# A decoder layer on one core: x loaded first, gate logits and decays among the first head's projections, similarity products in step 1, top-k two steps later

**Profiler page.** The page is one execution under the profiler, slowest core; times in us unless marked ns, Lnnn a source line. Parts: engine busy times, 40 slices in busy tenths (PEclk is TensorE's granted clock), DMA queues, the critical chain, the costliest instruction groups (busy, mean ns, idle before and its releaser), DMA issues.

```text
span 996.6 us, 16682 instructions
## 1 busy us (share of the span) xinstructions
PE 858.3 (86%) x5818; PEld 602.2 (60%) x5819; DVE 533.6 (54%) x1233; ACT 388.7 (39%) x834; POOL 338.0 (34%) x646
## 2 busy tenths in 40 slices
PE   6586869999999999999999966841899999999993
PEld 3434447676666776766867844641666667666662
DVE  1368756887877878868878731357431111111113
ACT  2353735555555546644565411102222222222220
POOL 0004754746458257455473580000050000000005
PEclk9998969999999999999999995995699999999997
DMA  7301113102120130031011101019428011111104
GB/s 208 110 0 33 37 22 76 21 8 69 23 63 14 23 75 14 10 75 22 13 33 22 38 1 27 1 57 372 159 74 287 26 32 32 32 32 32 32 17 127
DMA packets 100627, 58.46 MB, mean 59 GB/s; under 512 B 62088, under 2 KB 95952, under 8 KB 100560
## 3 DMA queue, kind: packets, MB, share of 16 engines
q1 hardware_dynamic: 99024, 53.38, 19.7%
q0 software_dynamic: 1536, 4.20, 1.4%
HBM read 43.00 MB, written 14.55 MB: 58 GB/s over the span
## 4 chain that ended last, share of the span: by engine, by line
PE 70%; DVE 8%; POOL 6%; ACT 6%; issue 5%; DMA 4%; SPq 1%; POOLq 0%; ACTq 0%; DVEq 0%
PE bank L1478 15%; PE bank L523 11%; PE bank L1524 8%; PE bank L531 3%; PE bank L653 3%; POOL inv L1223 2%; DVE y L936 2%; POOL term L1220 2%; PE bank L580 2%; PE bank L638 2%; PE bank L676 2%; PE bank L657 2%; PE bank L652 2%; PE bank L1509 2%; PE bank L537 2%
## 5 line engine op out<-in xcount | busy, mean ns | idle before, releaser
L936 DVE SCALAR_TENSOR_TENSOR y<-bank,cwh,y 128x510 f32<-128x510 f32 (+2 forms) x240 | 177.7, 743 | 65.2 <-ACT y L748 61.3
L523 PE MATMUL bank<-xnT,wbuf 128*128 128x512 f32 x320 | 161.5, 629 | 7.0 <-DVE y L936 6.6
L1478 PE MATMUL bank<-f_wgu,f_xgT 128*128 x368 | 118.8, 466 | 0.0
L1732 DVE TENSOR_TENSOR f_act<-f_sg,bank 128x352 f32<-128x352 f32 x62 | 32.2, 521 | 142.5 <-PE bank L1478 140.5
L1220 POOL TENSOR_TENSOR term<-inv,blk 128x126 f32<-128x126 f32 (+22 forms) x248 | 87.4, 352 | 54.4 <-DMA blk<-a_blocks 35.6
L523 PEld LDWEIGHTS bank<-xnT,wbuf 128*128 128x128 f32 x320 | 56.3, 196 | 69.2 <-issue 53.6
L1223 POOL TENSOR_TENSOR inv<-inv,term 128x126 f32<-128x126 f32 (+22 forms) x248 | 91.2, 368 | 19.4
L1803 POOL DMA_INDIRECT f_back<-slots_y,f_slot x16 | 15.4, 962 | 228.1 <-DMA slots_y<-f_yb 221.5
L1524 PE MATMUL bank<-f_wdn,f_actT 128*128 (+1 forms) x372 | 91.5, 387 | 0.8 <-ACT f_actT L1594 0.8
L1581 ACT ACTIVATE f_sg<-bank 128x352 f32<-128x352 f32 x62 | 28.7, 463 | 161.3 <-PE bank L1478 161.3
L1478 PEld LDWEIGHTS bank<-f_wgu,f_xgT 128*128 128x128 f32 x368 | 66.2, 190 | 36.8 <-issue 7.6
(11 more groups left out here) (209 smaller groups left out, 1572.1 us busy)
## 6 DMA issues: line engine op xcount, KB each, us to landing
f_wgu<-in_exp_gu SPq DMA_DIRECT2D x8, 1408.0 KB, 9.2
f_wdn<-in_exp_dn SPq DMA_DIRECT2D x8, 640.0 KB, 10.1
blk<-a_blocks SPq DMA_DIRECT2D x16, 256.0 KB, 3.9
slots_x<-oT SPq DMA_DIRECT2D x24, 128.0 KB, 1.8
f_xg<-slots_x SPq DMA_DIRECT2D x24, 128.0 KB, 2.0
slots_y<-f_yb SPq DMA_DIRECT2D x23, 128.0 KB, 1.7
wbuf<-in_Wk SPq DMA_DIRECT2D x16, 128.0 KB, 3.6
wbuf<-in_Wv SPq DMA_DIRECT2D x16, 128.0 KB, 3.5
```

What stands on the lines that cost most here:

```text
L523: last = mm(bankA[p % 2][:, :], wbuf[A.par][:, kt, wblk, :], xnT[:, kt, (p % 2) * 512:(p % 2 + 1) * 512], start=kt == 0, stop=kt == 1)
L936: v.scalar_tensor_tensor(out=y[p % 2][:, :, k:], in0=src[:, :, 0:SEQ - k], scalar=cwh[A.par][:, cb, 3 - k:4 - k], in1=y[p % 2][:, :, k:], ...
L1478: last = mm(gu[c][:, 0:FFH], xt[:, k, :], wgu[:, e, k, at:at + FFH], start=k == 0, stop=k == 1)
L1732: v.tensor_tensor(av[:, par, half * FFH:(half + 1) * FFH], sg[:, half, :], gu[2 * half + 1][:, 0:FFH], ALU.mult).then_inc(f_act, 1)
```

**Old kernel.**

| | us |
|---|---|
| median of 3 runs | 1000.08 |
| lowest and highest | 999.56, 1003.83 |
| the profiled execution's own time | 998.55 |
| span of its records | 996.6 |
| PE busy in the span | 858.3 (86%) |
| DVE busy | 533.6 (54%) |
| ACT busy | 388.7 (39%) |
| POOL busy | 338.0 (34%) |

**Reference program.**

```python
# x (4,256,256), ctx (4,256,64); HEADS=8, Dh=128, nh=2
xl = layernorm(x)
q, k, v = silu(causal_conv4(xl @ Wq)), silu(causal_conv4(xl @ Wk)), silu(causal_conv4(xl @ Wv))
q = l2norm(q) / sqrt(128); k = l2norm(k)
beta = 2 * sigmoid(xl @ Wb);  g = -exp(A_log) * softplus(xl @ Wa + dt_bias)
# scan over 256 positions, per batch row and head
state *= exp(g_t)
for j in range(2):
    u = (v_t[j] - k_t[j] @ state) * beta_t[j]
    state += outer(k_t[j], u)
o_t = q_t @ state
x += (rmsnorm(o) * norm_w * silu(xl @ Wg)) @ Wo

sim = (ctx @ Wcq.T) @ (ctx @ Wck.T).T / 16      # (4,256,256)
threshold = the 76th largest value of each row of sim
A = sigmoid(sim) * (sim >= threshold);  A = (A + A.T) / 2
x += (1 - gamma) * layernorm(x) + gamma * A
x += base_mlp(xl2) + sum of the two chosen experts' mlp(xl2)
```

**Patch.** x is loaded first and in four pieces, each with its own semaphore; ScalarE issues the loads of the masks and of the first head's weights. The similarity products leave the preamble and are spread over slots 0 to 10 of step 1; their buffers move from aT, TT[0] to kT[1], vtok[1], since aT and TT[0] are then in use. The similarities are written to DRAM at the end of step 1, and tile n is searched in step n+2 (tiles 6 and 7 both in step 8). The gate logits go into slot 0 of step 0, ahead of the first projection, the gate values into slots 0 and 1, and the mask products, with the decay products of head 0, into slot 3 of step 0 instead of slot 0. They use other PSUM banks (bankN, bankC instead of bankA).

```diff
+def number(A, B, C, E):
+    return A.h if A else B.h + 1 if B else C.h + 2 if C else E.h + 3
+FIRST_DECAYS = 3
+def items_at(place, step):
+    table = FILL[place]
+    if step == 0:
+        table = FILL[0] if place == FIRST_DECAYS else {} if place == 0 else table
+    return table.items()
+def tiles_of(step):
+    return [] if step < 2 else [step - 2] if step < HEADS else [HEADS - 2, HEADS - 1] if step == HEADS else []
...
-    flat = [w[:, :, :, :].rearrange("p b c n -> p (b c n)") for w in (aT, TT[0], TT[1])]
+    flat = [w[:, :, :, :].rearrange("p b c n -> p (b c n)") for w in (kT[1], vtok[1], TT[1])]
...
     def sync_program(sp):
-        (loads of ctx, Wcq, Wck, masks)
-        sp.dma_start(acc[:, :, :], dram["x"]...).then_inc(x_in, 16)
+        for i in range(4):
+            sp.dma_start(acc[:, 2 * i:2 * i + 2, :], x_rows[:, 2 * i:2 * i + 2, :]).then_inc(x_in[i], 16)
         (ten small loads)
+        (loads of ctx, Wcq, Wck)
...
         def step(A, B, C, E):
             if B:
                 gather(B)
             if A and A.h < HEADS - 1:
                 loads(A.h + 1)
+            s = number(A, B, C, E)
+            if 2 <= s <= HEADS:
+                tile_in(s - 1)
...
             if B:
                 scatter(B)
+            if s == 1:
+                tiles_out()
+                tile_in(0)
...
     def tensor_program(pe):
         pe.wait_ge(masks_in, 16)
-        context_products(pe)
         (transposes of xn)
-        (gate logits into bankA[0]; wait for the gates; mask products into bankA; wait for scal_done)
+        def gate_logits(): ...        # into bankN
+        def scalar_products(): ...    # into bankC
...
             fill(FIRST)
             if E:
                 out_sums(E)
             for slot in range(12):
                 if C:
                     scan(C, slot)
+                if s == 0 and slot == FIRST_DECAYS:
+                    scalar_products()
                 fill(slot)
+                if s == 1 and slot < 11:
+                    context_products(pe, slot, slot + 1)
                 if A and 6 <= slot < 10:
                     norm(A, slot - 6)
+                if s == 0 and slot == 0:
+                    gate_logits()
                 if A and slot < 10:
                     proj(A, slot)
...
     def scalar_program(act):
+        act.dma_start(masks[:, :], dram["masks"]).then_inc(masks_in, 16)
+        for i in (1, 2, 0, 3, 4):
+            act.dma_start(wbuf[0][:, :, i, :], head_weights(i, 0)).then_inc(w_in[0], 16)
+        nc.scalar.preload_act_table_set(LN_EXP)
         act.wait_ge(masks_in, 16)
-        context_copies(act)
-        nc.scalar.preload_act_table_set(LN_EXP)
...
+                if s == 0 and slot == 0:
+                    gate_values()
                 fill(slot)
+                if s == 0 and slot == FIRST_DECAYS:
+                    scalar_values()
+                if s == 1 and slot < 11:
+                    context_copies(act, slot, slot + 1)
                 if A and 2 <= slot:
                     silu(A, slot - 2)
...
     def vector_program(dve):
+                if s == 0 and slot == 0:
+                    gate_sums()
+                if s == 0 and slot == 1:
+                    gate_ends()
                 if A and 1 <= slot <= 10:
                     conv(A, slot - 1, (1,))
...
-                if A and slot == 0:
-                    topk(A, 0, 8)
+                if tiles and slot == 0:
+                    topk(tiles[0], 0, 8)
+                if not A and tiles and slot == 5:
+                    topk(tiles[0], 8, 2 * ROUNDS)
+                if not A and tiles and slot == 9:
+                    topk(tiles[1], 0, 2 * ROUNDS)
                 if B and slot == 9:
                     turn_blocks(B)
                 if A and slot == 10:
                     norm_sum(A, 0)
                     fold_beta(A)
                 if A and slot == 11:
-                    topk(A, 8, 2 * ROUNDS)
+                    if tiles:
+                        topk(tiles[0], 8, 2 * ROUNDS)
                     norm_sum(A, 1)
```

More of the change, by code:

```diff
@@ L123, in order_table @@
         for place in PLACES:
-            for stage, items in FILL[place].items():
+            for stage, items in items_at(place, step):
                 if 0 <= step - LAG[stage] < HEADS:
@@ L243, in attention @@
     masks_in = sem("masks_in")
-    x_in = sem("x_in")
+    x_in = [sem(f"x_in{i}") for i in range(4)]
     small_in = sem("small_in")
@@ L351, in item_done, with head_weights @@
         eng.wait_ge(b_mm, ORDER[kind, h, n] + 1)
+    def head_weights(i, h):
+        w, j = (("Wq", 0), ("Wk", 0), ("Wk", 1), ("Wv", 0), ("Wv", 1))[i]
+        return dram[w].rearrange("(k p) (j h n) -> p k j h n", p=P, n=DH, h=HEADS)[:, :, j, h, :]
     def sync_program(sp):
[L354 to L359, removed]
+        x_rows = dram["x"].rearrange("b s d -> (b s) d").rearrange("(n p) d -> p n d", p=P)
+        for i in range(4):
+            sp.dma_start(acc[:, 2 * i:2 * i + 2, :], x_rows[:, 2 * i:2 * i + 2, :]).then_inc(x_in[i], 16)
         sp.dma_start(wab[:, :, 0:16], dram["Wb"].rearrange("(k p) n -> p k n", p=P)).then_inc(small_in, 16)
@@ L367, in sync_program @@
         sp.dma_start(normw[:, :], dram["norm_w"].rearrange("(p a) -> p a", a=1)).then_inc(small_in, 16)
+        sp.dma_start(ctok.rearrange("p (n d) -> p n d", d=CTX),
+                     dram["ctx"].rearrange("b s d -> (b s) d").rearrange("(n p) d -> p n d", p=P)).then_inc(ctx_in, 16)
+        sp.dma_start(wqk[:, 0:CTX], dram["Wcq"]).then_inc(ctx_in, 16)
+        sp.dma_start(wqk[:, CTX:2 * CTX], dram["Wck"]).then_inc(ctx_in, 16)
         def weights(h):
-            for i, (w, j) in enumerate((("Wq", 0), ("Wk", 0), ("Wk", 1), ("Wv", 0), ("Wv", 1))):
-                src = dram[w].rearrange("(k p) (j h n) -> p k j h n", p=P, n=DH, h=HEADS)[:, :, j, h, :]
-                sp.dma_start(wbuf[h % 2][:, :, i, :], src).then_inc(w_in[h % 2], 16)
+            for i in range(5):
+                sp.dma_start(wbuf[h % 2][:, :, i, :], head_weights(i, h)).then_inc(w_in[h % 2], 16)
         def loads(h):
-            if h >= 2:
-                sp.wait_ge(topk_step, 2 * ROUNDS * (h - 1))
-            sp.dma_start(simw[h % 2][:, :], dram["sim"][h]).then_inc(sim_in[h % 2], 16)
             if h >= 2:
@@ L383, in loads, with tile_in, tiles_out @@
             weights(h)
-        weights(0)
+        def tile_in(n):
+            if n >= 2:
+                sp.wait_ge(topk_step, 2 * ROUNDS * (n - 1))
+            sp.dma_start(simw[n % 2][:, :], dram["sim"][n]).then_inc(sim_in[n % 2], 16)
+        def tiles_out():
+            for i in range(4):
+                sp.wait_ge(ctx_used, 8 + i)
+                sp.dma_start(dram["sim"][2 * i:2 * i + 2].rearrange("n p m -> p n m"),
+                             simout[:, i * 512:(i + 1) * 512].rearrange("p (n m) -> p n m", n=2)).then_inc(sim_out, 16)
+            sp.wait_ge(sim_out, 64)
         sp.wait_ge(zero_done, 1)
@@ L388, in sync_program @@
             sp.dma_start(dram["slots_x"][m], zero).then_inc(slots_zeroed, 16)
[L389 to L395, removed]
         diag = a_blocks.rearrange("(n q r i) -> q r n i", n=BC, q=BLOCKS, r=NB)
@@ L437, in step, with context_products @@
                 scatter(B)
+            if s == 1:
+                tiles_out()
+                tile_in(0)
         run_heads(step)
     PROJ = [1, 2, 0, 3, 4]
-    def context_products(pe):
+    def context_products(pe, first, end):
         mm = nc.tensor.matmul
-        pe.wait_ge(ctx_in, 48)
-        for i in range(11):
+        if first == 0:
+            pe.wait_ge(ctx_in, 48)
+        for i in range(first, end):
             bank = bankC[i % 2]
@@ L469, in context_products, with context_copies @@
             last.then_inc(ctx_mm, 1)
-    def context_copies(act):
+    def context_copies(act, first, end):
         dst = [hT[:, 0:512], hT[:, 512:T], wqkT, qcT[:, 0:512], qcT[:, 512:T], kcT[:, 0:512], kcT[:, 512:T]] \
             + [simout[:, i * 512:(i + 1) * 512] for i in range(4)]
-        for i, d in enumerate(dst):
+        for i, d in list(enumerate(dst))[first:end]:
             act.wait_ge(ctx_mm, i + 1)
@@ L491, in tensor_program @@
             last.then_inc(xnt_mm, 1)
[L492 to L512, removed]
@@ L513, in tensor_program, with gate_logits @@
-        last.then_inc(scal_mm, 1)
-        pe.wait_ge(scal_done, 4)
+        def gate_logits():
+            pe.wait_ge(small_in, 16 * 10)
+            pe.wait_ge(xnt_done, 4)
+            for n in range(BC // 2):
+                for kt in range(KT_H):
+                    for i, bc in enumerate((n, n + BC // 2)):
+                        last = mm(bankN[i * STEPS:(i + 1) * STEPS, n * 24:(n + 1) * 24], xnT[:, kt, bc * STEPS:(bc + 1) * STEPS], wab[:, kt, :],
+                                  start=kt == 0, stop=kt == 1)
+            last.then_inc(z_mm, 1)
@@ new lines, in scalar_products @@
+        def scalar_products():
+            pe.wait_ge(g_done, 1)
```

(98 more changed lines are left out.)

3 lines of the change are left out of this document (removed).

**After the run.**

| | before | after |
|---|---|---|
| median | 999.82 us (998.4 to 1003.83, 4 runs) | 974.1 us (972.51 to 977.93, 4 runs) |
| profiled execution | 998.55 us | 975.16 us |
| its span | 996.6 us | 973.3 us |

The account below looks back on a forecast made before the run. A serial preamble bounds the kernel until the first head's projections can be drained, then VectorE's convolutions pace step 0. Terms 14 + 17 + 1 + 4 - 6 - 1 = 29 us off, so 971 us, range 961 to 981.

Parts of the forecast that it names:

- rstd no longer waits for the context copies: Preamble: with x loaded first, VectorE's 15.01 us wait for rstd shrinks to about 1 us, some 14 us off the path.
- an earlier x: Preamble: x may land a little sooner than near 9.7 us, 1 us gained.
- Projections right behind the logits: Preamble: of 21.4 us from the logits' end to the end of the first projections about 4 remain, 17 us off.
- The decays in slot 3 cost step 0 some 6 us: Step 0: scalar and decay products, exponentials and table switches stand ahead of projection 3; 6 us not hidden by convolutions.
- The top-k leaves the end of step 0: End of step 0: top-k rounds from 83.37 to 88.74 leave; gram products also wait for other work, so 4 us gained.
- Context products in step 1 almost for nothing: Step 1: they fit TensorE's 8.72 us idle time and smaller gaps; a shorter pause may spare a clock fall.
- The double top-k ahead of turning the blocks in step 8: Step 8: the double search fills VectorE's 17.91 us idle stretch but stands ahead of turning the blocks, 1 us lost.

**Why the prediction was right in its sum, and where its steps missed.**

The forecast was 971 us, 961 to 981; the kernel took 974.1 us against 999.8. The main cause of the gain is that the first projection's drain starts at 23.9 us instead of 55.8: two stretches of serial work no longer stand ahead of it, the similarity products of the context and the chain from the gate logits to the decays. Step 0 gave 6.2 of this back, and the decay products of the next head start 25.7 us sooner. With both put back at once, and everything else of the change left in, the kernel took 988.7 us, so together they are worth about 15 of the 25.7 us (9 to 21 by the intervals). That the sum came so near is in part luck: the 4 us for the top-k do not reach the next head's products, and 4.2 us that step 1 gained behind its start, which the sum put at nothing, stand in their place.

- **rstd no longer waits for the context copies: forecast 14 us, and 1 for an earlier x; measured 16.8.** VectorE's wait for rstd went from 15.01 to 0.68 us and rstd from 27.75 to 10.98. From the finished statistics to the logarithm that starts rstd 14.44 us became 0.11, that is 14.3; the table load that stood there (1.28 us) now runs while x is on its way. The other 2.4 us are the statistics, finished at 10.54 instead of 12.98: the last of x landed only 0.5 us sooner, but with four pieces most of it was worked on while the rest arrived. By themselves the loads are worth nothing: with them alone changed in the kernel before, where rstd still waited for the context copies, it took 1003.2 us, ratio 1.0016 (0.9987 to 1.0045).
- **Projections right behind the logits: forecast 17 us, measured 15.2.** From the end of the logits to the first drain the kernel took 18.9 us before and takes 3.7 now. The forecast left 4 us of 21.4 by the end of the second projection; it is 5.8, since the first projection ran at a slow pace (3.73 us, where later ones take 1.98). Of the two table loads that the forecast put in this stretch one stood there (1.28 us at 48.00); the other comes behind the second drain.
- **The decays in slot 3 cost step 0 some 6 us: measured 6.2.** VectorE's convolutions stand still for 6.31 us, while TensorE works off the decay products and ScalarE switches tables for their exponentials and back. TensorE's own pace is not the cause, as a kernel whose fourth and fifth projection took 3.70 us instead of 5.40 had a hole of 6.30. With the gate chain put back ahead of the projections that stretch of step 0 took 25.7 us, as before, instead of 32.1.
- **The top-k leaves the end of step 0: forecast 4 us, measured 3.9 there, but nothing for the next head's products.** From the turned norms to the first gram eviction 8.1 us became 4.3. But the next head's decay products start 14.7 us behind the turned norms before and after, since TensorE waits there for a product of GpSimd, for 3.40 us instead of 1.16. So the 3.9 us help only the blocks that are to be inverted. With the top-k alone moved in the kernel before, the time was 999.6 us, ratio 0.9992 (0.9967 to 1.0017): what steps 0 and 1 gained was gone again by the end of step 10.
- **Context products in step 1 almost for nothing: missed as put.** From gram eviction to gram eviction step 1 took 63.8 us with them and 60.7 without, in the changed kernel; with the gate chain in front as well, 64.6 and 63.2. They cost 1.4 to 3.1 us. That this did not show in the sum has to do with TensorE's pause of 8.72 us ahead of the inverted blocks, which was gone, and the granted clock behind it, which stayed at 1.00 where its mean was 0.66. How much of that is the products' doing is not shown: in the two kernels without products in step 1 the pause was 0.64 and 1.51 us, and behind it the clock stayed at 1.00 in the first and fell in the second, to 0.70 and 0.73 in two stretches of 6 us.
- **The double top-k ahead of turning the blocks in step 8: forecast 1 us, measured 2.1.** The search of the second tile ended that much after the blocks had landed. With the context products and the gate chain both put back the same search was over in time, and VectorE stood idle for 0.17 us until the blocks landed; so this term is not a fixed price.

By points of the path 16.8 + 15.2 - 6.2 = 25.8 us were gained up to the end of step 0, and the next head's decay products start 25.7 us sooner (70.69 against 96.36). From there to the first gram eviction of step 2 the kernel took 53.4 us instead of 57.6, context products included, which makes 29.9; 27.7 were left after step 8, where the forecast had 29. Another 0.8 us went in steps 9 and 10 and 3.6 behind the attention, where the code is the same.

A second thing was missing in the forecast: it took each term for the price of one move. Put back alone, the context products cost 10.5 us, where rstd moved by 14.5; put back alone, the gate chain cost 5.5 us (with intervals that overlap a little), where the first drain moved by 9.3, since its hole in step 0 closed. Nor does all of the chain's shortening come from its place: GpSimd's product that the decays need no longer waits for the mask products. Before, TensorE idled 3.00 us for it; with the chain back in front but GpSimd's order as changed, the decay products followed the mask products without a pause. With both moves put back the first drain still came 10.7 us sooner than before: 3.0 us are this wait, 2.3 were there at rstd, with no table load ahead of it, and most of the other 5.4 is TensorE's pace, which was quicker in that execution and is not shown to be an effect of the change. How the 10 us between the two moves and the whole gain divide in the times stays open.

**What to carry to other kernels.**

In a software pipeline an earlier start of the first stage is worth most of its length (31.9 us at the first drain here, 25.7 in the time), so look in the preamble for what the first long stage does not need, and move it to where engines wait for something else; 15 us of 1000 came from two such moves. Sum along points of the path and not by parts: an insertion can open a hole on the engine that paces the stage (6.3 us here), and put back alone a part may cost less than the interval that it had occupied. Work that is only deferred to a later step, as the top-k here, may be worth nothing at the end though it gains 4 us where it stood, when the next thing waits for another engine.

**What the runs showed of the hardware that was not expected.**

The same 64 small matmuls of the gate logits took 3.62 us in three of the kernels and 2.05 us in four, one execution of each, and not by where they stood. The kernel before and the one in which the top-k alone was moved run the same instructions on TensorE up to there:

```profile
33.24 3.62 PE L497 MATMUL bank<-wab,xnT 128*64 128x24 f32 x64 [0.78 <-ACT xnT L719]
```

```profile
32.82 2.05 PE L513 MATMUL bank<-wab,xnT 128*64 128x24 f32 x64 [0.81 <-ACT xnT L735]
```

The eight matmuls of the first two projections took 3.70 us in two kernels and 4.86 to 6.43 us in the other five, and not in step with the logits: with the top-k alone moved they took 6.37. The windows of these stretches show a granted clock of 1.00 in all of the slow cases of the logits and of 0.88 to 1.00 in the fast ones, so that they do not show the cause; the durations of the logits differ about as the two levels of 1.2 and 2.4 GHz do. For the pauses later on the rows do show it: in the changed kernel TensorE was busy for 0.63 us of the 10 us before 580, the granted clock of the next 10 us, with 9.93 busy, was 0.50 (1.2 GHz), and of the 10 us behind them 0.78. By the Trainium skill, page "TensorE: Matmul & The Clock Gate", section "What's actually happening", the throttled clock is the default and activity releases it. These rows agree.

A switch of ScalarE's table took 1.28 us in every row, and the next activation started within 0.02 us (35.64 + 1.28 = 36.92, and the SiLU starts at 36.93). By the Trainium skill, page "ScalarE: Activation LUTs", section "What ACT_TABLE_LOAD costs", a load takes about 1283 ns, with which the trace agrees, and a switch about 2.66 us with a drain; here no drain beside the load shows, and the row counts: the load began 0.01 us after the last activation of the decays had ended.
